# Quantised layer of an eight-layer kernel: gates' maxima from PSUM, the grid's clip on ScalarE, x's maximum in two parts, late constants inside the first MoE

## Chip, cores and metric

One Trainium2 chip, one NeuronCore. The metric is the device time of one execution in microseconds (us); lower is better.

## What is computed

The input `x` (8 batches of 128 tokens of 128 features, float32) runs through eight layers, each `x = x + f(layernorm(x))`: attention 0, a mixture of experts (MoE, 8 experts, 6 of them taken), attention 1, a **quantised gated layer**, a recurrent layer with matrix memory, a second MoE (16 experts), attention 2, and a ternary layer. The change lies in the quantised layer and in the first MoE. Of the reference, the quantised layer:

```python
def act_qdq(x):
    qmax = 2.0 ** (ACT_BITS - 1) - 1.0                      # ACT_BITS = 16
    scale = jnp.maximum(jnp.max(jnp.abs(x)) / qmax, 1e-12)  # one scale for the whole tensor
    return jnp.clip(jnp.round(x / scale), -qmax - 1.0, qmax) * scale
def fixed_qdq_u16(x):
    scale = 1.0 / 65536.0
    return jnp.clip(jnp.round(x / scale), 0.0, 65535.0) * scale
...
x = act_qdq(x)                                   # x: 8 x 128 tokens of 128, after a layer norm
up = act_qdq(x @ lpbq_dequant(w_up).T)           # 384 features
gate = act_qdq(x @ lpbq_dequant(w_gate).T)
sig = fixed_qdq_u16(jax.nn.sigmoid(gate))
gate = act_qdq(gate * sig)
o = act_qdq(gate * up)
return o @ lpbq_dequant(w_down).T
```

Each `act_qdq` needs the largest absolute value of a whole tensor before any element of it can be rounded. There are five: x, up, gate, gate * sig, and o.

## The kernel before

Five engine programs are written out by hand, one function per layer and engine, with the order within each engine fixed by the code and semaphores between engines (`names` lists those that count steps; `then_inc` counts up, `wait_ge` waits). `steps.mark` and `steps.settle` are a semaphore of an engine with itself: `settle` waits until all marked instructions have ended.

All 1024 tokens are on the chip. In the quantised layer activations stand feature-major: `XQ` is 128 x 1024, and `GA` (gate), `UP` (up) and `SG` (sigmoid) are three chunks (HQ = 3) of 128 x 1024. These and others are slots of one SBUF tensor, `arena` in the profile. Rounding to the nearest integer is an addition of MAGIC = 1.5 * 2**23 and a subtraction.

**The rounds.** Stage 0 is x, 1 the gate, 2 up, 3 gate * sig, 4 the product. In each, VectorE puts a maximum per partition into `colmax` (count `q_max`); TensorE's `spread(stage)` multiplies it into `MK`, a matmul of `col_max` with the identity ("the spread"; count `q_spread`); VectorE's `scale(stage)` takes the row maximum, scales it to `qs` and inverts it to `qr` (count `scale_ready`).

**x.** VectorE's `normalised` (L1071) writes each tile of 128 tokens once GpSimd has its `rstd`; `quantised` begins with the last two tiles, then reduces all of `xnF` (L1183). On GpSimd `late_constants` stands first in the layer, directly behind the last `rstd` of attention 1: ten memsets and a causal mask, for later layers and for the rounding.

**Gate and up.** Twelve matmuls of 128 x 512 (j = 0 to 5 gate, 6 to 11 up; two records each in the profile) go to six PSUM banks `QB`. ScalarE copies each bank to `GA` or `UP` (`evac_bank`, L855), and VectorE reduces a whole chunk from SBUF (`chunk_max`, L1197). The spread of the gate's maximum stands behind matmul j = 8. Once its scale is there, ScalarE does the first half of the rounding (`first_rounding`, L859, multiply and add MAGIC) for three chunks and VectorE the second (`finish_rounding`, L1211).

**Sigmoid and grid.** For each chunk ScalarE takes the sigmoid (L869), then times 65536 plus MAGIC (L872, rounding to the grid). VectorE takes the minimum with MAGIC + 65535 and removes MAGIC (L1231), multiplies by 1/65536 and the gate (L1233) and reduces (L1235). GpSimd rounds `UP` as soon as the scale of stage 2 is there (L597 and L599, three chunks). After the fourth spread TensorE runs `context_gates` (L2040), 32 matmuls for the recurrent layer, before the fifth spread.

**The first MoE.** q = 0 to 9 are five chunks (four routed, one shared) for each half of the tokens. TensorE does `gate_up(q)` and `down(q - 2)`, ScalarE the silu, VectorE the product with up (`HU`, L1637), GpSimd the product with the router's weights (`H`, L576), which `down` waits for. At q = 4 VectorE works out the second half's router weights (L1602 to L1627), which TensorE then transposes (L1974). From q = 6 GpSimd prepares keys and values of attention 1; at the end VectorE normalises its first tiles (`xn`, L1071).

## Time and profile before

| | |
|---|---|
| median of 3 runs | 452.33 us (450.67, 452.33, 454.93) |
| the profiled execution | 451.97 us, span 449.8 us |
| busy | TensorE 359.9 us (80%), VectorE 290.8 (65%), ScalarE 204.0 (45%), GpSimd 178.3 (40%) |
| mean granted TensorE clock | 0.883 of 2.4 GHz |

The span is the time between the first and the last instruction that the profile shows; the rest of an execution's time lies around it. PE is TensorE, DVE VectorE, ACT ScalarE, POOL GpSimd. L1071 is line 1071 of the kernel. A share of busy time says little here, since the engines take turns within each layer; the chain of waits and the timelines of single stretches say more.

### The profile page before, as it was taken

The page shows a single profiled execution, that of the slowest core. Times are in us where ns is not written, and L with a number is a line of the kernel's source. Part 1 is how long each engine was busy: PE and PEld are TensorE (multiplying, and loading weights), DVE is VectorE, ACT ScalarE, POOL GpSimd, SP SyncE. Part 2 cuts the span into 40 slices and gives each one's busy share as a digit, 9 for nine tenths or more (in the row PEclk, how much of TensorE's full clock was granted, in tenths as well). Part 3 has the DMA queues.
Part 4 walks back from the last instruction along what each step waited for, and adds up shares of the span by engine and source line. Part 5 has one row for each costly group of instructions (what it writes and reads, how often), then busy time and mean ns, then how long its engine had stood idle before and what let it go on. Part 6 is the DMA issues. An engine that isn't in the chain of part 4 may idle for free.

```text
span 449.8 us, 8759 instructions
## 1 busy us (share of the span) xinstructions
PE 359.9 (80%) x2918; PEld 237.5 (53%) x2918; DVE 290.8 (65%) x801; ACT 204.0 (45%) x416; POOL 178.3 (40%) x332
## 2 busy tenths in 40 slices
PE   6799968699789864945979977579999789868965
PEld 5365654456555543334978533346666556545353
DVE  3578855377677846588752776674256678758763
ACT  2356553243346541783303756234222346554575
POOL 3546731328265524026021065534448356633000
PEclk9699998699999996985998968568999999998965
DMA  6770001230000000000000000008273000000001
GB/s 167 208 152 1 3 2 30 65 86 7 3 1 1 2 2 1 1 0 0 1 0 1 2 0 0 3 3 160 25 143 46 0 1 1 4 2 0 0 1 47
DMA packets 20247, 13.23 MB, mean 29 GB/s; under 512 B 8409, under 2 KB 17006, under 8 KB 20206
## 3 DMA queue, kind: packets, MB, share of 16 engines
q1 hardware_dynamic: 20206, 12.70, 13.2%
q8 instruction: 24, 0.39, 0.4%
q14 instruction: 17, 0.14, 0.1%
HBM read 5.88 MB, written 0.52 MB: 14 GB/s over the span
## 4 chain that ended last, share of the span: by engine, by line
PE 42%; DVE 16%; issue 9%; ACT 9%; POOL 5%; POOLq 0%; DVEq 0%; ACTq 0%
PE bank_nat L1983 5%; PE bank_nat L1984 5%; PE bank_nat L1832 4%; PE bank_nat L1806 4%; PE bank L2040 3%; PE bank L1850 3%; ACT arena L736 3%; PE bank L1995 2%; PE bank_skq L1995 2%; POOL h_rstd L617 2%; DVE xn_all L1071 1%; PE bank_nat L1697 1%; DVE arena L1233 1%; DVE q_tok_max L1500 1%; DVE chunk_max L1197 1%
## 5 line engine op out<-in xcount | busy, mean ns | idle before, releaser
L1500 DVE TENSOR_REDUCE q_tok_max<-bank_nat 128x8 f32<-128x1024 f32 x48 | 56.5, 1218 | 13.9 <-PE bank_nat L1806 13.9
L576 POOL TENSOR_TENSOR arena<-arena,w_by_row 128x512 f32<-128x512 f32 x24 | 31.0, 1296 | 40.8 <-DMA w_by_row<-w_top_t 13.9
L1637 DVE TENSOR_TENSOR arena<-arena,bank_nat 128x512 f32<-128x512 f32 x24 | 16.5, 687 | 37.5 <-ACT arena L821 27.3
L821 ACT ACTIVATE arena<-bank_nat 128x512 f32<-128x512 f32 x28 | 16.7, 597 | 45.6 <-PE bank_nat L1984 45.6
L1806 PE MATMUL bank_nat<-arena,q_feat 32*128 32x512 f32 x192 | 28.3, 657 | 8.6 <-ACT arena L736 6.4
L1983 PE MATMUL bank_nat<-xn_group_feat,w_gate 128*128 128x512 f32 x56 | 33.5, 683 | 0.0
L1984 PE MATMUL bank_nat<-xn_group_feat,w_up 128*128 128x512 f32 x56 | 31.6, 649 | 0.0
L736 ACT ACTIVATE arena<-bank_nat 128x1024 f32<-128x1024 f32 x24 | 24.6, 1024 | 12.8 <-PE bank_skq L1832 12.8
L1832 PE MATMUL bank_nat<-arena 32*128 32x256 f32 x192 | 27.2, 399 | 2.5 <-DVE q_tok_max L1500 2.5
L509 POOL TENSOR_TENSOR arena<-k_feat,headmask 128x512 f32<-128x512 f32 x24 | 25.4, 1058 | 8.6 <-PE bank_nat L1806 6.7
L467 POOL TENSOR_TENSOR var_eps<-mean_var,eps_col 128x1 f32<-128x1 f32 x32 | 6.1, 191 | 56.6 <-DVE mean_var L1044 38.5
L1832 PE MATMUL bank_skq<-arena 32*128 32x256 f32 x192 | 27.2, 400 | 0.0
L1850 PE MATMUL bank<-arena,v_placed 128*32 128x128 f32 x768 | 25.9, 276 | 0.1
L736 ACT ACTIVATE arena<-bank_skq 128x1024 f32<-128x1024 f32 x24 | 24.4, 1019 | 0.0
L1697 PE MATMUL bank_nat<-ident 128*128 128x128 f32 x152 | 21.2, 304 | 2.3 <-POOL warm L456 2.3
L534 POOL COPY v_placed<-v_tok 128x64 f32<-128x64 f32 x48 | 9.9, 241 | 31.2 <-PE bank L1850 23.7
L1697 PEld LDWEIGHTS bank_nat<-ident 128*128 128x128 f32 x152 | 20.7, 221 | 2.3 <-POOL warm L456 2.3
L1850 PEld LDWEIGHTS bank<-arena,v_placed 128*32 128x32 f32 x768 | 19.5, 109 | 3.6 <-issue 2.3
L1832 PEld LDWEIGHTS bank_nat<-arena 32*128 32x128 f32 x192 | 16.8, 184 | 7.7 <-issue 7.1
L1984 PEld LDWEIGHTS bank_nat<-xn_group_feat,w_up 128*128 128x128 f32 x56 | 12.1, 216 | 16.2 <-issue 16.2
L912 ACT ACTIVATE arena<-bank_skq,a_tok 128x128 f32<-128x128 f32 x64 | 17.8, 378 | 6.1 <-PE bank_skq L2130 3.1
L1535 DVE TENSOR_TENSOR x_res<-x_res,bank 128x128 f32<-128x128 f32 x24 | 6.9, 287 | 19.8 <-PE bank L1874 13.8
(338 smaller groups left out, 928.6 us busy)
## 6 DMA issues: line engine op xcount, KB each, us to landing
w_by_row<-w_top_t SPq DMA_DIRECT2D x24, 256.0 KB, 4.5
x_res<-in_x_dram SPq DMA_DIRECT2D x2, 256.0 KB, 3.0
ctx_tok<-in_ctx_dram SPq DMA_DIRECT2D x2, 256.0 KB, 3.3
t_nat<-in_L_ffn_w_dram SPq DMA_DIRECT2D x2, 256.0 KB
w_gate<-in_L_ffn_Wg_dram SPq DMA_DIRECT2D x1, 512.0 KB, 4.1
w_up<-in_L_ffn_Wu_dram SPq DMA_DIRECT2D x1, 512.0 KB, 5.1
w_down<-in_L_ffn_Wd_dram SPq DMA_DIRECT2D x1, 512.0 KB, 4.4
w_gate<-in_L_ffn_w_gate_dram SPq DMA_DIRECT2D x1, 256.0 KB, 3.5
```

The costliest lines, as they stand in the source:

```text
L509: g.tensor_tensor(KM[:, k], kt, hm4[:, :].unsqueeze(2).to_broadcast([P, 4, P]), ALU.mult).then_inc(S["km_ready"], 1)
L576: g.tensor_tensor(H[:, Q % 2, :], HU[:, r % 2, :], WB[:, r % WB_SLOTS, :], ALU.mult).then_inc(S["h_ready"], 1)
L736: s.activation(flat(PTs[:, k, r]), [NAT[:, 0:1024], SKQ[:, :]][r], ACT.Exp, scale=ATT_SCALE).then_inc(S["exp_done"], 1)
L912: last = s.activation(DD[:, k, h, :], [OB, MK][st][:, j * P:(j + 1) * P], ACT.Exp, bias=T.at(atok, off)[:, h:h + 1])
L1500: v.tensor_reduce(top, sc, AX.X, ALU.max).then_inc(S["max_ready"], 1)
L1697: mm(bank[:, 0:P], ident[:, :], ident[:, :], start=True, stop=True)
L1806: mm(B[i][:, :], QT[rows, k, :], KM[rows, k].rearrange("p j k -> p (j k)"), start=True, stop=True).then_inc(S["s_done"], 1)
L1832: last = mm(B[4 * (i % 2) + i // 2][:, 2 * P * r:2 * P * (r + 1)], KL[rows, k, r], QZ[rows, r].rearrange("p j q -> p (j q)"), start=True, ...
L1850: last = mm(MY[32 * c:32 * c + 32, r * P:(r + 1) * P], VM[:, k, r, w:w + 32], PTs[:, k, r, 4 * i + c, :], start=(r == 0 and i == 0), stop= ...
L1983: mm(SC[Q % 2][:, :], Wg[m.m][:, c * P:(c + 1) * P], XT[:, gq, :], start=True, stop=True)
L1984: mm(PT[Q % 2][:, :], Wu[m.m][:, c * P:(c + 1) * P], XT[:, gq, :], start=True, stop=True).then_inc(S["gu_done"], 1)
L1995: last = mm(yb[:, t * P:(t + 1) * P], H[:, Q % 2, t * P:(t + 1) * P], Wd[m.m][:, c, :], start=(c == 0 and t == 0), stop=(c == m.routed), s ...
```

## The change

Four things. **x's maximum** is taken in two parts: seven tiles while the last one waits for its rstd, then the last tile, then the larger of the two. **The gates' maxima** are reduced by VectorE from the six PSUM banks (`gate_bank_max`), and ScalarE's copy of a gate bank waits for that (`gate_seen`); the spread of the gate's maximum stands behind j = 7. **The grid**: the gate is kept as minus gate / 65536 (`qs_gate`), the sigmoid takes a scale of -65536, and a third ScalarE pass, Relu of (MAGIC + 65535 - y), clips the grid; VectorE's minimum pass goes, and its product reads (s - 65535) times the gate. VectorE rounds the third gate chunk alone, and works out the scale of stage 2 ahead of the loop. **`late_constants(q)`** is called from GpSimd's `moe` for the first MoE, in five pieces at q = 4 to 8; of `HP` only the two padding columns are set.

```diff
         magic = sb("magic_col", [P, 1])
+        clip = sb("clip_col", [P, 1])
+        gate_max = sb("gate_max", [P, 2 * HQ])
+        qs_gate = sb("q_scale_gate", [P, 1])
...
-            def late_constants():
-                g.memset(GWP[:, :, :, :], 0.0)
-                g.memset(zeros[:, :], 0.0)
-                g.memset(NMCH[:, :, :], 0.0)
-                g.memset(negmagic[:, :], -MAGIC)
-                g.memset(magic[:, :], MAGIC).then_inc(consts, 1)
-                steps.mark(g.memset(VL[:, :, :, :], 0.0))
-                steps.mark(g.memset(CMASK[:, :, :], 0.0))
-                steps.mark(g.memset(half8[:, :], -0.5))
-                steps.mark(g.memset(HP[:, :, :, :], 0.0))
-                steps.settle()
-                steps.mark(g.memset(VL[:, :, :, 16:17], 1.0))
-
-                g.affine_select(out=CMASK[:, :, :], in_=CMASK[:, :, :], compare_op=ALU.is_ge, fill=NEG, base=0,
-                                pattern=[[0, 4], [1, P]], channel_multiplier=-1).then_inc(consts, 1)
+            def late_constants(q):
+                if q == 4:
+                    g.memset(GWP[:, :, :, :], 0.0)
+                elif q == 5:
+                    g.memset(zeros[:, :], 0.0)
+                    g.memset(negmagic[:, :], -MAGIC)
+                    g.memset(clip[:, :], MAGIC + 65535.0)
+                    steps.mark(g.memset(VL[:, :, :, :], 0.0))
+                elif q == 6:
+                    g.memset(NMCH[:, :, :], 0.0)
+                    g.memset(magic[:, :], MAGIC).then_inc(consts, 1)
+                elif q == 7:
+                    steps.mark(g.memset(CMASK[:, :, :], 0.0))
+                    steps.mark(g.memset(half8[:, :], -0.5))
+                    g.memset(HP[:, :, :, 0:P + 2:P + 1], 0.0)
+                elif q == 8:
+                    steps.settle()
+                    steps.mark(g.memset(VL[:, :, :, 16:17], 1.0))
+                    g.affine_select(out=CMASK[:, :, :], in_=CMASK[:, :, :], compare_op=ALU.is_ge, fill=NEG, base=0,
+                                    pattern=[[0, 4], [1, P]], channel_multiplier=-1).then_inc(consts, 1)
 
             def keys_by_head(a, T, off=0):
...
                         rstd_group(m.layer + 1, 0)
+                    if m.m == 0:
+                        late_constants(q)
...
             def quantised():
-                late_constants()
-
                 pool.wait_ge(S["scale_ready"], C + 3)
...
                     act.wait_ge(S["up_gate_done"], C + j + 1)
+                    if i == 0:
+                        act.wait_ge(S["gate_seen"], C + j + 1)
                     s.activation([GA, UP][i][:, c, 512 * h:512 * h + 512], QB[b][:, :], ACT.Copy).then_inc(S["bank_evac"], 1)
...
                 act.wait_ge(consts, 8)
                 act.wait_ge(S["scale_ready"], C + 2)
+                act.wait_ge(S["bank_evac"], C + 2 * HQ)
                 def sigmoid(c):
                     act.wait_ge(S["q_done_v"], C + c + 1)
-                    s.activation(SG[:, c, :], GA[:, c, :], ACT.Sigmoid).then_inc(S["sig_done"], 1)
-
-                    act.wait_ge(S["sig_done"], C + c + 1)
-                    s.activation(SG[:, c, :], SG[:, c, :], ACT.Identity, scale=65536.0, bias=magic[:, :]).then_inc(S["sig_ready"], 1)
+                    s.activation(SG[:, c, :], GA[:, c, :], ACT.Sigmoid, scale=-65536.0).then_inc(S["sig_done"], 1)
+                    act.wait_ge(S["sig_done"], C + 2 * c + 1)
+                    s.activation(SG[:, c, :], SG[:, c, :], ACT.Identity, scale=65536.0, bias=magic[:, :]).then_inc(S["sig_done"], 1)
+                    act.wait_ge(S["sig_done"], C + 2 * c + 2)
+                    s.activation(SG[:, c, :], SG[:, c, :], ACT.Relu, scale=-1.0, bias=clip[:, :]).then_inc(S["sig_ready"], 1)
 
                 for c in range(2):
                     first_rounding(c, GA[:, c, :], 1)
                     evac_bank(8 + 2 * c)
                     evac_bank(9 + 2 * c)
-                sigmoid(0)
-                first_rounding(2, GA[:, 2, :], 1)
-                sigmoid(1)
-                sigmoid(2)
+                for c in range(HQ):
+                    sigmoid(c)
                 setup_late()
 
                 for stage, src in ((3, SG), (4, UP)):
                     act.wait_ge(S["scale_ready"], C + stage + 1)
                     for c in range(1, HQ):
-                        first_rounding(2 * (stage - 3) + HQ + c - 1, src[:, c, :], stage)
+                        first_rounding(2 * (stage - 3) + c + 1, src[:, c, :], stage)
 
             def recurrent():
                 s.activation(warm[:, 1:2], warm[:, 0:1], ACT.Exp)
...
             def quantised():
-                for t in range(NT - 2, NT):
-                    steps.mark(normalised(3, xnF[:, t, :], Tile(t)))
+                def x_max(part, a, b):
+                    steps.mark(normalised(3, xnF[:, b - 1, :], Tile(b - 1)))
+                    steps.settle()
+                    steps.mark(v.tensor_reduce(chmax[:, 3, part:part + 1], xnF[:, a:b, :].rearrange("p t d -> p (t d)"), AX.X, ALU.max,
+                                               apply_absolute_value=True))
+
+                x_max(0, 0, NT - 1)
+                x_max(1, NT - 1, NT)
                 steps.settle()
 
...
-                v.tensor_reduce(colmax[:, 0:1], xnF[:, :, :].rearrange("p t d -> p (t d)"), AX.X, ALU.max,
-                                apply_absolute_value=True).then_inc(S["q_max"], 1)
+                v.tensor_reduce(colmax[:, 0:1], chmax[:, 3, 0:2], AX.X, ALU.max).then_inc(S["q_max"], 1)
                 scale(0)
...
-                def chunk_max(i, c):
-                    dve.wait_ge(S["bank_evac"], C + (8 + 2 * c if i else HQ + c + 1))
-                    steps.mark(v.tensor_reduce(chmax[:, i, c:c + 1], [GA, UP][i][:, c, :], AX.X, ALU.max,
-                                               apply_absolute_value=True))
+                def gate_bank_max(j):
+                    dve.wait_ge(S["up_gate_done"], C + j + 1)
+                    v.tensor_reduce(gate_max[:, j:j + 1], QB[j][:, :], AX.X, ALU.max, apply_absolute_value=True).then_inc(S["gate_seen"], 1)
+
+                def chunk_max(c):
+                    dve.wait_ge(S["bank_evac"], C + 8 + 2 * c)
+                    steps.mark(v.tensor_reduce(chmax[:, 1, c:c + 1], UP[:, c, :], AX.X, ALU.max, apply_absolute_value=True))
 
                 def all_max(i, stage):
                     steps.settle()
                     v.tensor_reduce(colmax[:, stage:stage + 1], chmax[:, i, :], AX.X, ALU.max).then_inc(S["q_max"], 1)
 
-                def whole_rounding(x, stage):
+                def whole_rounding(x, stage, back):
                     steps.mark(v.tensor_scalar(x, x, qr[:, stage:stage + 1], MAGIC, ALU.mult, ALU.add))
                     steps.settle()
-                    return v.tensor_scalar(x, x, -MAGIC, qs[:, stage:stage + 1], ALU.add, ALU.mult)
-
-                def finish_rounding(n, dst, stage):
+                    return v.tensor_scalar(x, x, -MAGIC, back, ALU.add, ALU.mult)
+
+                def finish_rounding(n, dst, back):
                     dve.wait_ge(S["first_rounded"], C + n + 1)
-                    return v.tensor_scalar(dst, QA[:, n % 2, :], -MAGIC, qs[:, stage:stage + 1], ALU.add, ALU.mult)
-
-                for c in range(HQ):
-                    chunk_max(0, c)
-                all_max(0, 1)
-                chunk_max(1, 0)
+                    return v.tensor_scalar(dst, QA[:, n % 2, :], -MAGIC, back, ALU.add, ALU.mult)
+
+                for j in range(2 * HQ):
+                    gate_bank_max(j)
+                dve.wait_ge(S["gate_seen"], C + 2 * HQ)
+                v.tensor_reduce(colmax[:, 1:2], gate_max[:, :], AX.X, ALU.max).then_inc(S["q_max"], 1)
                 scale(1)
                 dve.wait_ge(S["scale_ready"], C + 2)
-                finish_rounding(0, GA[:, 0, :], 1).then_inc(S["q_done_v"], 1)
-                chunk_max(1, 1)
-                finish_rounding(1, GA[:, 1, :], 1).then_inc(S["q_done_v"], 1)
-                chunk_max(1, 2)
+                steps.mark(v.tensor_scalar(qs_gate[:, :], qs[:, 1:2], -1 / 65536, None, ALU.mult))
+                chunk_max(0)
+                steps.settle()
+                finish_rounding(0, GA[:, 0, :], qs_gate[:, :]).then_inc(S["q_done_v"], 1)
+                chunk_max(1)
+                finish_rounding(1, GA[:, 1, :], qs_gate[:, :]).then_inc(S["q_done_v"], 1)
+                chunk_max(2)
                 all_max(1, 2)
+                whole_rounding(GA[:, 2, :], 1, qs_gate[:, :]).then_inc(S["q_done_v"], 1)
+                scale(2)
                 for c in range(HQ):
-                    if c == 1:
-                        finish_rounding(2, GA[:, 2, :], 1).then_inc(S["q_done_v"], 1)
-
                     dve.wait_ge(S["q_done_v"], C + c + 1)
                     dve.wait_ge(S["sig_ready"], C + c + 1)
                     sg = SG[:, c, :]
-                    steps.mark(v.tensor_scalar(sg, sg, MAGIC + 65535.0, -MAGIC, ALU.min, ALU.add))
-                    steps.settle()
-                    steps.mark(v.scalar_tensor_tensor(sg, sg, 1 / 65536, GA[:, c, :], ALU.mult, ALU.mult))
+                    steps.mark(v.scalar_tensor_tensor(sg, sg, -65535.0, GA[:, c, :], ALU.add, ALU.mult))
                     steps.settle()
                     steps.mark(v.tensor_reduce(chmax[:, 2, c:c + 1], sg, AX.X, ALU.max, apply_absolute_value=True))
-                    if c == 0:
-                        scale(2)
                 all_max(2, 3)
...
                     mm(QB[b][:, :], WQT[:, 1 - i, c, :], XQ[:, 512 * h:512 * h + 512], start=True, stop=True).then_inc(S["up_gate_done"], 1)
-                    if j == 8:
+                    if j == 7:
                         spread(1)
```

VectorE in the quantised layer, from the gate matmuls to the first rounding (`scale_ready` is the scale's count, `bank_evac` ScalarE's copies). Before:

```order
L1197 TENSOR_REDUCE chunk_max<-arena 128x1 [waits bank_evac] x3
L1202 TENSOR_REDUCE col_max<-chunk_max 128x1 [waits dve_step]
L1197 TENSOR_REDUCE chunk_max<-arena 128x1 [waits bank_evac]
L1169 TENSOR_REDUCE row_max_all<-bank_skq 128x1 [waits q_spread]
L1171 TENSOR_SCALAR q_scale<-row_max_all 128x1 [waits dve_step]
L1175 RECIPROCAL q_inv<-q_scale 128x1 [waits dve_step]
L1211 TENSOR_SCALAR arena<-arena,q_scale 128x1024 [waits first_rounded,scale_ready]
```

After:

```order
L1212 TENSOR_REDUCE gate_max<-bank_nat 128x1 [waits up_gate_done] x4
L1212 TENSOR_REDUCE gate_max<-bank_skq 128x1 [waits up_gate_done]
L1212 TENSOR_REDUCE gate_max<-bank 128x1 [waits up_gate_done]
L1234 TENSOR_REDUCE col_max<-gate_max 128x1 [waits gate_seen]
L1185 TENSOR_REDUCE row_max_all<-bank_skq 128x1 [waits q_spread]
L1187 TENSOR_SCALAR q_scale<-row_max_all 128x1 [waits dve_step]
L1191 RECIPROCAL q_inv<-q_scale 128x1 [waits dve_step]
L1237 TENSOR_SCALAR q_scale_gate<-q_scale 128x1 [waits scale_ready]
L1216 TENSOR_REDUCE chunk_max<-arena 128x1 [waits bank_evac]
L1229 TENSOR_SCALAR arena<-arena,q_scale_gate 128x1024 [waits first_rounded,dve_step]
```

The reduces read the banks and wait for the matmuls instead of the copies, and no reduce stands any more between the gates' maximum and `row_max_all`.

ScalarE, from the first sigmoid to the copies for attention 2 (`k_feat`). Before:

```order
L869 ACTIVATE arena<-arena 128x1024 [waits q_done_v]
L872 ACTIVATE arena<-arena,magic_col 128x1024 [waits sig_done]
L859 ACTIVATE arena<-arena,magic_col,q_inv 128x1024
L869 ACTIVATE arena<-arena 128x1024 [waits q_done_v]
L872 ACTIVATE arena<-arena,magic_col 128x1024 [waits sig_done]
L869 ACTIVATE arena<-arena 128x1024 [waits q_done_v]
L872 ACTIVATE arena<-arena,magic_col 128x1024 [waits sig_done]
L671 ACTIVATE k_feat<-bank_nat 128x512 [waits su_done] x2
```

After:

```order
L880 ACTIVATE arena<-arena 128x1024 [waits q_done_v]
L882 ACTIVATE arena<-arena,magic_col 128x1024 [waits sig_done]
L884 ACTIVATE arena<-arena,clip_col 128x1024 [waits sig_done]
L880 ACTIVATE arena<-arena 128x1024 [waits q_done_v]
L882 ACTIVATE arena<-arena,magic_col 128x1024 [waits sig_done]
L884 ACTIVATE arena<-arena,clip_col 128x1024 [waits sig_done]
L880 ACTIVATE arena<-arena 128x1024 [waits q_done_v]
L882 ACTIVATE arena<-arena,magic_col 128x1024 [waits sig_done]
L884 ACTIVATE arena<-arena,clip_col 128x1024 [waits sig_done]
L679 ACTIVATE k_feat<-bank_nat 128x512 [waits su_done] x2
```

One rounding with `q_inv` is gone, three passes with `clip_col` are in, and no table load stands among them.

GpSimd in the first MoE, from the first product with the router's weights (`w_by_row`). Before:

```order
L576 TENSOR_TENSOR arena<-arena,w_by_row 128x512 x6
L509 TENSOR_TENSOR arena<-k_feat,headmask 128x512
L576 TENSOR_TENSOR arena<-arena,w_by_row 128x512
L477 TENSOR_TENSOR var_eps_group<-mean_var_group,eps_col 128x4
L478 COPY mean<-mean_var_group 128x4
L480 TENSOR_TENSOR rstd<-var_eps_group,minus_half 128x4
L519 TENSOR_TENSOR arena<-k_feat,group_side 128x256
L521 TENSOR_TENSOR arena<-arena,minus_other_side 128x256
L576 TENSOR_TENSOR arena<-arena,w_by_row 128x512
```

After:

```order
L584 TENSOR_TENSOR arena<-arena,w_by_row 128x512 x4
L491 MEMSET gate_feat 128x768
L584 TENSOR_TENSOR arena<-arena,w_by_row 128x512
L493 MEMSET zeros 128x128
L494 MEMSET minus_magic 128x1
L495 MEMSET clip_col 128x1
L496 MEMSET v_placed_l 128x512
L584 TENSOR_TENSOR arena<-arena,w_by_row 128x512
L498 MEMSET nm_third_by_head 128x1024
L499 MEMSET magic_col 128x1
L517 TENSOR_TENSOR arena<-k_feat,headmask 128x512
L584 TENSOR_TENSOR arena<-arena,w_by_row 128x512
```

The memsets stand behind the products of q = 3, 5, 6 (and, further on, behind the rstd of q = 7 and the product of q = 8).

## Rows read from the trace of the kernel before

**Rows 1.** The page: part 4, chain by engine, and part 5, one group of instructions.

```profile
PE 42%; DVE 16%; issue 9%; ACT 9%; POOL 5%; POOLq 0%; DVEq 0%; ACTq 0%
...
L1500 DVE TENSOR_REDUCE q_tok_max<-bank_nat 128x8 f32<-128x1024 f32 x48 | 56.5, 1218 | 13.9 <-PE bank_nat L1806 13.9
```

**Rows 2.** Timeline of VectorE, 167 to 174 us: start, duration, line, operation.

```profile
167.66 0.32 DVE L1071 TENSOR_SCALAR xn_all<-x_res,mean,rstd 128x128 f32<-128x128 f32 x1
168.81 4.13 DVE L1071 TENSOR_SCALAR xn_all<-x_res,mean,rstd 128x128 f32<-128x128 f32 x1 [0.83 <-POOL rstd L470]
172.98 1.22 DVE L1183 TENSOR_REDUCE col_max<-xn_all 128x1 f32<-128x1024 f32 x1
```

**Rows 3.** Timeline of GpSimd, 168 to 174 us.

```profile
168.72 0.74 POOL L487 MEMSET gate_feat<- 128x768 f32 x1
...
171.47 1.40 POOL L495 MEMSET h_padded<- 128x1560 f32 x1
```

**Rows 4.** Timeline of VectorE, 183 to 189 us.

```profile
183.43 3.47 DVE L1197 TENSOR_REDUCE chunk_max<-arena 128x1 f32<-128x1024 f32 x3 [5.71 <-ACT arena L855]
...
187.01 1.21 DVE L1197 TENSOR_REDUCE chunk_max<-arena 128x1 f32<-128x1024 f32 x1
188.14 0.28 DVE L1169 TENSOR_REDUCE row_max_all<-bank_skq 128x1 f32<-128x128 f32 x1
```

**Rows 5.** Timeline of TensorE, 184 to 187 us.

```profile
184.30 2.74 PE L2081 MATMUL bank_nat<-arena,wq_feat 128*128 128x512 f32 x6
187.15 0.38 PE L2060 MATMUL bank_skq<-ident,col_max 128*128 128x128 f32 x1
```

**Rows 6.** Timeline of ScalarE, 185 to 196 us.

```profile
188.90 1.24 ACT L859 ACTIVATE arena<-arena,magic_col,q_inv 128x1024 f32<-128x1024 f32 x1 [2.09 <-DVE q_inv L1175]
...
193.09 1.07 ACT L869 ACTIVATE arena<-arena 128x1024 f32<-128x1024 f32 x1
194.19 1.15 ACT L872 ACTIVATE arena<-arena,magic_col 128x1024 f32<-128x1024 f32 x1
195.24 1.23 ACT L859 ACTIVATE arena<-arena,magic_col,q_inv 128x1024 f32<-128x1024 f32 x1
```

**Rows 7.** Timeline of GpSimd, 199 to 210 us.

```profile
199.34 2.05 POOL L597 TENSOR_SCALAR arena<-arena,q_inv 128x1024 f32<-128x1024 f32 x1 [25.67 <-DVE q_inv L1175]
```

**Rows 8.** Timeline of VectorE, 195 to 208 us.

```profile
195.44 0.69 DVE L1231 TENSOR_SCALAR arena<-arena 128x1024 f32<-128x1024 f32 x1 [0.79 <-ACT arena L872]
196.17 1.23 DVE L1233 SCALAR_TENSOR_TENSOR arena<-arena 128x1024 f32<-128x1024 f32 x1
...
205.12 2.01 DVE L1233 SCALAR_TENSOR_TENSOR arena<-arena 128x1024 f32<-128x1024 f32 x1
```

**Rows 9.** Timeline of all engines, 208 to 220 us.

```profile
208.63 0.79 PE L2060 MATMUL bank_skq<-ident,col_max 128*128 128x128 f32 x2 [5.05 <-DVE col_max L1202]
...
218.44 0.21 DVE L1257 TENSOR_SCALAR col_max<-w_max,q_scale 128x1 f32<-128x1 f32 x1
...
219.57 0.49 PE L2060 MATMUL bank_skq<-ident,col_max 128*128 128x128 f32 x2
```

**Rows 10.** Windows: busy us and instructions by engine, granted clock (PEclk), DMA.

```profile
208.00:209.00 1.00, 0.37 (x1) 0.37 (x2) 0.54 (x2) 0.00 (x0) 0.90 (x2) 0.50 0.00 0
...
215.00:216.00 1.00, 1.00 (x12) 1.00 (x11) 1.00 (x2) 0.00 (x0) 0.00 (x0) 1.00 0.00 0
```

**Rows 11.** Timeline of all engines, 109 to 115 us.

```profile
109.75 2.05 DVE L1071 TENSOR_SCALAR xn<-x_res,mean,rstd 128x128 f32<-128x128 f32 x2
...
110.39 1.32 POOL L576 TENSOR_TENSOR arena<-arena,w_by_row 128x512 f32<-128x512 f32 x1
...
114.59 2.05 PE L1995 MATMUL bank<-w_down,arena 128*128 128x128 f32 x16
```

**Rows 12.** Timeline of all engines, 90 to 94 us.

```profile
90.87 0.79 DVE L1612 TENSOR_TENSOR probs_pad<-r_exp,r_rec 128x32 f32<-128x32 f32 x1
...
93.67 0.66 PE L1974 MATMUL bank_skq<-ident,w_top_copies 128*128 128x128 f32 x4 [0.45 <-DVE w_top_copies L1627]
```

10 lines of the change are left out of this document (5 added, 5 removed).

## The prediction

> **What bounds the kernel now.** I read the page first: TensorE holds 42% of the chain that ended last, VectorE 16%, ScalarE 9% [rows 1]. So no engine's total decides; each stage has its own bound. The change touches two stages, the first MoE (about 76 to 117 us) and the quantised layer (168 to 230 us), so I read the chain and then the engines' timelines there.
>
> The quantised layer is five rounds of one pattern: VectorE finds a maximum, TensorE spreads it over the partitions, VectorE makes a scale, and only then can the tensor be rounded. Almost nothing crosses a round, so a microsecond before a spread is a microsecond of the kernel. The five spreads start at 174.25 (0.05 behind the reduce in [rows 2]), 187.15 [rows 5], 194.71, 208.63 and 219.57 us [rows 9]. The reader is to see in VectorE's timeline that the last `normalised` step of this layer takes 4.13 us [rows 2], while the same instruction takes 0.32 us just ahead of it; and that GpSimd starts its late constants at 168.72 and runs them without a gap until 172.87 [rows 3]. VectorE's instruction ends 0.07 us after that gap: it stood behind the whole run of memsets.
>
> **The head of the layer.** Without the memsets behind the last rstd (ends 168.77), the order is: tile 6 normalised until 167.98; the maximum of seven tiles; tile 7 normalised; its maximum; the maximum of two columns. A TENSOR_REDUCE is 1.22 us for 1024 elements and 0.28 for 128 [rows 2, 4], so 1.04 ns per element: seven tiles (896) cost 1.09 and end at 169.1. Tile 7 follows, 0.32 to 169.45, its maximum 0.28 to 169.75, the last one 0.16 to 169.95. TensorE is free (its transposes end at 168.6), so the spread starts at 170.0 instead of 174.25. **Gain 4.25 us.**
> The wait lasted over nine memsets. The Trainium skill ("SBUF — State Buffer", section "Who interferes with whom") says that VectorE in its two-port mode and GpSimd take a shared pair of ports for one whole instruction while the other stands still. By that, VectorE would have come in behind the first memset, near 169.5, and this term would be 0.8; the trace disagrees (172.94), and the measurement decides.
>
> **The gates' maxima.** Before, VectorE reads each gate chunk from SBUF after ScalarE has copied it: three reduces end at 186.9, the all-maximum at 187.1, the spread starts at 187.15, and VectorE, inside the first `chunk_max` of the up half, reads it only at 188.14 [rows 4]. After, it reduces each bank as its matmul ends. A PSUM read costs the same as an SBUF one (1218 ns for 1024, [rows 1]), so 512 elements cost 0.69 against 0.86 us from one bank's matmul to the next [rows 5]: it keeps up. In coordinates of before, the sixth gate matmul ends at 184.46, its maximum at 185.2, q_max at 185.4. The spread now stands one matmul earlier, behind the eighth, which ends near 186.1, so TensorE's order and not q_max sets it: 186.05, result at 186.55. VectorE is free then; its three small steps (0.66) give the scale at 187.2 against 188.8. ScalarE's new wait for `gate_seen` lets its copies of banks 3 to 5 end 0.6 to 1.2 us later, at 185.85 for bank 5, still ahead of the seventh matmul's copy; behind it in the queue stand the first rounding at 187.3 and, on TensorE, matmul 8, which needs bank 2: all there in time. **Gain 1.6 us.**
>
> **The sigmoid round.** Count from the first rounding's start (188.90 before [rows 6]). ScalarE runs rounding 0, two copies, rounding 1, two copies, and sigmoid 0 at +4.2, as now. Then a chunk costs 1.10 from sigmoid to grid, 1.19 from grid to clip, 1.05 from clip to the next sigmoid, the clip priced at the 1.15 us of the grid pass that it is nearest to [rows 6] (bounds: 1.05 of the sigmoid, 1.24 of the rounding). Three chunks of 3.34 end at +14.35, where the present grid passes end at +13.25. One rounding leaves ScalarE, three clips come.
> VectorE now does the third gate chunk itself, two passes of 0.7 to 0.75 (the nearest row has 0.69 [rows 8]), and the scale of the up half at +7.9 instead of +10.3, so GpSimd's six passes (from 199.34 now [rows 7]) start 2.5 us earlier as well. In the loop VectorE loses the pass of 0.69 to 1.46 us and keeps the product (1.23 free, 2.01 against a GpSimd pass [rows 8]) and the reduce of 1.22. It is now always done ahead of ScalarE: chunk 2's clip ends at +14.35, the product runs to +15.6 free or +16.4 against GpSimd, the reduce and the all-maximum take 1.45. The spread starts at +17.1 to +17.85; GpSimd is likely in its fourth pass then, so I take +17.4. Now it is +19.73. **Gain 2.3 us (1.9 to 2.65).**
> The grid pass is 1.15 us on ScalarE and the pass it replaces 0.69 on VectorE when undisturbed. The Trainium skill ("ScalarE: Activation LUTs", "Rules for kernel authors") sends maximum and minimum to VectorE, which speaks against this step; judged pass by pass it would make this term a loss of 1.1 instead of a gain, but the chain in this round goes through VectorE.
> No table load stands between the passes of the changed ScalarE order.
>
> **Behind it.** From the fourth spread on, nothing is changed, and two chains run to the fifth: VectorE's ends at 218.65, TensorE's gate matmuls at 219.57 [rows 9]. TensorE starts them at half clock (0.50, 1.2 GHz), having waited for 5.05 us, and is at 2.4 GHz by 215 [rows 10]. In the changed kernel it waits some 1.7 us there instead. If the clock is higher earlier, VectorE's chain caps the gain at 0.9; if not, it is 0. **I take 0.5.**
>
> **The first MoE.** The memsets are spread over q = 4 to 8. The product H on GpSimd is done some 3 us ahead of the `down` that needs it (for q = 8 at 111.71 against 114.59 [rows 11]). NMCH and magic (1.0 us) put H of q = 7 at 104.9 instead of 104.58, CMASK and its like (0.7) H of q = 8 at 111.0; both are covered, and without that cover they would cost up to 1.7. The later keys and values have 1.7 us of idle ahead of the next step. No DMA moves: the spreads of w wait on other products.
> GWP's memset (0.74 [rows 3]) comes directly behind the H of q = 3, and there VectorE's `probs_pad`, two SBUF inputs, already takes 0.79 instead of 0.19 us since it stands behind H; from it the chain goes to `w_top_copies` and to TensorE, which waits 0.45 for it [rows 12]. If VectorE also stands behind the memset, this costs 0.74; if not, 0. The nearest row is the one of the head, which stood behind them all: **cost 0.7 us.**
> At 109.75 two `xn` normalisations take 2.05 us together and end where GpSimd's product does [rows 11], against 0.32 for such a one alone, and the chain goes through them. GpSimd is shifted by 0.4 to 0.7 there: they may end 0.8 earlier or 0.8 later. I take 0. The smaller memset of HP has no one behind it.
>
> **Sum.** 4.25 + 1.6 + 2.3 + 0.5 - 0.7 = 7.95 us. The profiled execution took 451.97, so 444.0; the median of three is 0.36 above it: **444.4 us**. With every open term at its good end (2.65, 0.9, 0, and 0.8 gained at the `xn`) it is 442.1, at its bad end (1.9, 0, 0.74, and 0.8 lost) 446.1.
>
> **Rivals.**
> - The memset of GWP holds up nobody: 443.7. Against it speaks the 4.13 us row; for it, that this row is of another kind of VectorE instruction (one input, not two). The Trainium skill ("SBUF — State Buffer", "Who interferes with whom") has a two-input instruction contend only with a GpSimd instruction that reads SBUF, which a memset doesn't; no row of this trace has that pair. Chance 0.25.
> - Everything at its good end, 442.1: 0.06.
> - The gates' maxima bring nothing, because the spread behind the eighth matmul or the held copies make the scale as late as now: 446.0. For it: the spread's place, not q_max, is already the bound. 0.11.
> - The memsets only change their victim: behind each H of the MoE a run without a wait joins it, and VectorE stands behind both. All of it on the chain (the run of 4.15 us [rows 3] without HP's 1.40, and some 0.85 for the ones, the mask and the small new pieces: 3.6 instead of 0.7) gives 447.3. Against: only two places of that stretch have VectorE waiting. 0.12.
> - Slower: the half clock at which TensorE comes out of a wait, as at 208 [rows 10], stays through the twelve up and gate matmuls, which now come 4 us sooner after the last wait. Each would take 1.71 instead of 0.86: 6.9 us for the eight ahead of the spread and some 2.8 behind: 454.1. It decides once 9 of 12 are slow. Against: now the clock is back at full before the first of them. 0.04.
> - My forecast: 0.42.
>
> A change of 1% (4.5 us) is about what a measurement of this kernel can tell from none. Faster by more than that is below 447.8, which holds the forecast, the first three rivals and part of the fourth: 0.87. Same 0.10, slower 0.03. The range is 441.8 to 448.3: the bounds of the terms, widened up to the rivals at 446 and 447.3 and by the scatter of the runs shown.
>
> **What would show it.** The last `normalised` of the layer at about 0.32 us, and the first spread near 170.7 (170.0 and the 0.7 from the MoE). Reduces of 0.69 us, one behind each gate matmul. Then the distances between spreads: first to second 12.9 now and 11.8 after; second to fourth 21.5 now and 18.4 to 19.1 after; fourth to fifth 10.9 now and 10.0 to 10.9 after. In the MoE, `probs_pad` at 1.5 us says that the memset blocks it, at 0.8 that it doesn't. I would be wrong through a clip pass of over 1.3 us, a clock that falls inside the twelve matmuls, or a `down` that waits for H.

## The result: 439.4 us, below the forecast's range, and what repeats made of it

| | before | after |
|---|---|---|
| first comparison, median of 4 runs each | 451.50 us (450.50 to 454.93) | 439.38 us (439.19 to 446.34) |
| ratio, 95% interval | | 0.9736 [0.9697, 0.9776] |
| profiled execution, its span | 451.97, 449.8 us | 439.53, 437.7 us |
| mean granted clock of TensorE | 0.883 | 0.927 |
| the same two kernels compared again, twice | | 0.9779 [0.9685, 0.9874]; 0.9885 [0.9815, 0.9956] |
| all executions of this study | median 451.2 us (445.8 to 457.9, 88 runs) | median 443.1 us (439.0 to 447.8, 14 runs) |

The change makes the kernel faster: all three intervals lie below 1. Whether it is faster by more than 2% is not settled, since the first interval lies below 0.98, the second spans it and the third lies above. The forecast was 444.4 us, 441.8 to 448.3; the first comparison lies under that range, the pooled median of 443.1 inside it. The ratios leave out single executions far above the fastest of their kernel; the lists and the pooled medians leave out none. The experiments ran on four chips, and the pooled medians mix them.

**The profile after.** The page shows the same picture as [rows 1], since most of the kernel is untouched:

```profile
PE 41%; DVE 13%; ACT 10%; issue 9%; POOL 5%; DMA 1%; POOLq 0%; SPq 0%; DVEq 0%; ACTq 0%
...
L1516 DVE TENSOR_REDUCE q_tok_max<-bank_nat 128x8 f32<-128x1024 f32 x48 | 56.5, 1218 | 13.3 <-PE bank_nat L1822 13.2
```

The head of the layer on VectorE (timeline; compare [rows 2]). The last `normalised` takes 0.34 us; the reduce of seven tiles (1.09) stands ahead of it, and two short reduces follow:

```profile
167.01 1.09 DVE L1175 TENSOR_REDUCE chunk_max<-xn_all 128x1 f32<-128x896 f32 x1
168.01 0.34 DVE L1081 TENSOR_SCALAR xn_all<-x_res,mean,rstd 128x128 f32<-128x128 f32 x1
168.38 0.29 DVE L1175 TENSOR_REDUCE chunk_max<-xn_all 128x1 f32<-128x128 f32 x1
168.71 0.15 DVE L1199 TENSOR_REDUCE col_max<-chunk_max 128x1 f32<-128x2 f32 x1
```

The gates' maxima and the sigmoid round on VectorE (compare [rows 4, 8]). The reduces keep up with the banks (0.17 us idle ahead of each), and in the round VectorE now waits for ScalarE (0.83), where it was the late one:

```profile
175.04 0.69 DVE L1212 TENSOR_REDUCE gate_max<-bank_nat 128x1 f32<-128x512 f32 x1 [2.65 <-PE bank_nat L2097]
...
179.33 0.69 DVE L1212 TENSOR_REDUCE gate_max<-bank 128x1 f32<-128x512 f32 x1 [0.17 <-PE bank L2097]
180.05 0.16 DVE L1234 TENSOR_REDUCE col_max<-gate_max 128x1 f32<-128x6 f32 x1
...
189.76 1.23 DVE L1251 SCALAR_TENSOR_TENSOR arena<-arena 128x1024 f32<-128x1024 f32 x1
...
196.36 1.23 DVE L1251 SCALAR_TENSOR_TENSOR arena<-arena 128x1024 f32<-128x1024 f32 x1 [0.83 <-ACT arena L884]
```

ScalarE (compare [rows 6]): the first rounding, and the last sigmoid, grid and clip passes; the clip costs 1.15:

```profile
182.03 1.24 ACT L869 ACTIVATE arena<-arena,magic_col,q_inv 128x1024 f32<-128x1024 f32 x1 [0.34 <-issue]
...
192.86 1.04 ACT L880 ACTIVATE arena<-arena 128x1024 f32<-128x1024 f32 x1
193.93 1.15 ACT L882 ACTIVATE arena<-arena,magic_col 128x1024 f32<-128x1024 f32 x1
195.11 1.15 ACT L884 ACTIVATE arena<-arena,clip_col 128x1024 f32<-128x1024 f32 x1
```

GpSimd in the round (compare [rows 7]): the first pass of each chunk starts 0.11 to 0.16 us behind VectorE's product and is the one that takes longer, 2.05 to 2.11, where the second pass takes 1.12:

```profile
189.92 2.05 POOL L605 TENSOR_SCALAR arena<-arena,q_inv 128x1024 f32<-128x1024 f32 x1 [22.15 <-DVE q_inv L1191]
192.07 1.12 POOL L607 TENSOR_SCALAR arena<-arena,q_scale 128x1024 f32<-128x1024 f32 x1
```

TensorE's spreads (compare [rows 5, 9]): the first, second, fourth and fifth start at 168.91, 180.84, 199.09 and 209.17.

```profile
168.91 0.80 PE L2076 MATMUL bank_skq<-ident,col_max 128*128 128x128 f32 x2 [1.13 <-DVE col_max L1199]
...
180.84 0.39 PE L2076 MATMUL bank_skq<-ident,col_max 128*128 128x128 f32 x2
...
199.09 0.80 PE L2076 MATMUL bank_skq<-ident,col_max 128*128 128x128 f32 x2 [1.11 <-DVE col_max L1220]
199.68 8.73 PE L2056 MATMUL bank<-ctx_feat,gate_feat 128*72 128x128 f32 x64
...
209.17 0.49 PE L2076 MATMUL bank_skq<-ident,col_max 128*128 128x128 f32 x2 [0.18 <-DVE col_max L1273]
```

The first MoE at q = 4, all engines (compare [rows 12]): GWP's memset begins at 90.40 behind H, and `probs_pad` ends at 90.51 all the same; TensorE waits 0.45, as before:

```profile
89.19 1.27 POOL L584 TENSOR_TENSOR arena<-arena,w_by_row 128x512 f32<-128x512 f32 x1 [5.15 <-PE bank_skq L2011]
...
89.88 0.63 DVE L1628 TENSOR_TENSOR probs_pad<-r_exp,r_rec 128x32 f32<-128x32 f32 x1
90.40 0.74 POOL L491 MEMSET gate_feat<- 128x768 f32 x1
...
92.51 0.66 PE L1990 MATMUL bank_skq<-ident,w_top_copies 128*128 128x128 f32 x4 [0.45 <-DVE w_top_copies L1643]
```

**Where the 12.1 us of span went.** From these rows and those of before: the entry (from the start of the span to `probs_pad` of q = 4) 1.0, from there to the last rstd 0.0, the head (last rstd to first spread) 5.48 to 1.14, first spread to first rounding 14.65 to 13.12, first rounding to fourth spread 19.73 to 17.06, fourth to fifth 10.94 to 10.08, and behind it 230.23 to 228.53. The entry and the last two hold no changed code, so 3.6 us of the 12.1 need another reason.

### The profile page after: what moved, and what is told of

It is laid out like the page before. It is cut to its first block, busy times and chain, and to the rows that moved or that the text cites. A ratio compares the mean times of both kernels' runs of the same rounds, so it can differ in the third digit from the quotient of the medians.

```text
span 437.7 us, 8773 instructions
## 1 busy us (share of the span) xinstructions
PE 353.4 (81%) x2918; PEld 235.7 (54%) x2918; DVE 284.4 (65%) x805; ACT 206.3 (47%) x418; POOL 176.3 (40%) x333
## 4 chain that ended last, share of the span: by engine, by line
PE 41%; DVE 13%; ACT 10%; issue 9%; POOL 5%; DMA 1%; POOLq 0%; SPq 0%; DVEq 0%; ACTq 0%
PE bank_nat L1999 5%; PE bank_nat L2000 5%; PE bank_nat L1848 4%; PE bank_nat L1822 4%; PE bank L1866 3%; ACT arena L744 3%; PE bank L2011 3%; PE bank_skq L2011 2%; POOL h_rstd L625 2%; PE bank_nat L1713 1%; PE bank L2056 1%; PE bank_nat L2097 1%; DMA w_by_row<-w_top_t 1%; DVE q_tok_max L1516 1%; DVE xn L1081 1%
## 5 line engine op out<-in xcount | busy, mean ns | idle before, releaser
L829 ACT ACTIVATE arena<-bank_nat 128x512 f32<-128x512 f32 x28 | 16.7, 598 | 41.5 <-PE bank_nat L2000 41.4
L1999 PE MATMUL bank_nat<-xn_group_feat,w_gate 128*128 128x512 f32 x56 | 30.8, 634 | 0.0
L2000 PE MATMUL bank_nat<-xn_group_feat,w_up 128*128 128x512 f32 x56 | 30.1, 621 | 0.0
L2011 PEld LDWEIGHTS bank_skq<-w_down,arena 128*128 128x128 f32 x112 | 15.3, 201 | 11.1 <-POOL arena L584 5.9
```

The source lines that it names most:

```text
L1999: mm(SC[Q % 2][:, :], Wg[m.m][:, c * P:(c + 1) * P], XT[:, gq, :], start=True, stop=True)
L2000: mm(PT[Q % 2][:, :], Wu[m.m][:, c * P:(c + 1) * P], XT[:, gq, :], start=True, stop=True).then_inc(S["gu_done"], 1)
L2011: last = mm(yb[:, t * P:(t + 1) * P], H[:, Q % 2, t * P:(t + 1) * P], Wd[m.m][:, c, :], start=(c == 0 and t == 0), stop=(c == m.routed), s ...
```

## Experiments

Stage lengths (us) of one profile of each run; "head" is the last rstd to the first spread, "gates" on to the first rounding, "round" on to the fourth spread, "rest" all behind the fifth. "Fall" is how long the first spread started behind the moment at which TensorE's granted clock fell to half, "back" how long after the spread it stood at full again, both from the records of the granted clock (full is 2.4 GHz, half 1.2). The rest is good to 0.05 us, since spans are given to a tenth. The timed ratio is to the kernel before, timed beside each run. A row of stages is one execution, and a median that of all executions of its run.

| run | median us (n) | ratio [95%] | head | gates | round | 4th to 5th | rest | fall | back |
|---|---|---|---|---|---|---|---|---|---|
| before | 452.33 (3) | | 5.48 | 14.65 | 19.73 | 10.94 | 230.23 | 7.3 | 3.0 |
| e13, before again | 449.97 (8) | 1.0005 [0.995, 1.006] | 2.22 | 17.45 | 19.73 | 10.08 | 227.93 | 4.1 | 9.6 |
| e14, before again | 451.43 (1) | | 5.48 | 17.25 | 19.74 | 10.08 | 228.03 | 7.9 | 9.2 |
| after | 439.38 (4) | 0.9736 [0.970, 0.978] | 1.14 | 13.12 | 17.06 | 10.08 | 228.53 | 3.5 | 3.3 |
| e12, after again | 442.14 (4) | 0.9779 [0.969, 0.987] | 1.14 | 13.01 | 17.07 | 10.07 | 228.84 | 3.7 | 3.1 |
| e18, after again | 444.88 (6) | 0.9885 [0.982, 0.996] | 1.14 | 15.80 | 17.06 | 10.08 | 232.21 | 4.1 | 9.7 |
| e1 | 447.78 (10) | 0.9974 [0.993, 1.002] | 1.69 | 17.33 | 19.75 | 10.08 | 227.96 | 4.3 | 9.3 |
| e2 | 440.93 (4) | 0.9827 [0.974, 0.991] | 1.47 | 13.83 | 17.07 | 10.08 | 228.19 | 3.5 | 3.3 |
| e3 | 448.17 (6) | 0.9895 [0.980, 0.999] | 1.14 | 13.41 | 20.47 | 10.08 | 233.51 | 2.9 | 3.9 |
| e4 | 443.83 (4) | 0.9891 [0.981, 0.997] | 1.14 | 14.44 | 17.07 | 10.93 | 230.31 | 3.3 | 3.5 |
| e5 | 440.40 (4) | 0.9789 [0.973, 0.985] | 1.14 | 13.44 | 17.06 | 10.09 | 228.22 | 3.1 | 3.7 |
| e8 | 442.84 (4) | 0.9865 [0.981, 0.993] | 1.15 | 13.31 | 18.28 | 10.88 | 230.12 | 3.4 | 3.4 |
| e17 | 443.99 (6) | 0.9891 [0.984, 0.995] | 1.15 | 13.19 | 16.63 | 10.13 | 229.79 | 3.4 | 3.4 |
| e6 | 450.33 (8) | 1.0003 [0.997, 1.004] | 2.07 | 17.72 | 19.75 | 10.89 | 230.15 | 4.3 | 9.3 |
| e7 | 449.82 (8) | 0.9997 [0.995, 1.004] | 2.21 | 17.04 | 19.74 | 10.94 | 230.31 | 4.9 | 8.7 |
| e9, 1 product | 442.03 (4) | 0.9770 [0.968, 0.986] | 1.34 | 13.03 | 17.06 | 10.08 | 228.57 | 3.8 | 3.1 |
| e10, 2 products | 441.81 (4) | 0.9801 [0.974, 0.987] | 1.67 | 12.92 | 17.06 | 10.08 | 228.73 | 3.9 | 2.9 |
| e15, 4 products | 444.41 (10) | 0.9904 [0.985, 0.996] | 2.32 | 15.33 | 17.06 | 10.09 | 228.82 | 4.9 | 8.7 |
| e16, 8 products | 444.59 (4) | 0.9864 [0.980, 0.993] | 3.62 | 13.51 | 17.06 | 10.28 | 229.50 | 5.7 | 4.7 |
| e11, 13 products | 446.70 (10) | 0.9878 [0.983, 0.992] | 5.24 | 12.97 | 17.06 | 10.08 | 228.58 | 7.2 | 3.0 |

### The parts of the change

**e1: the constants alone, on the kernel before.**

```diff
-                late_constants()
...
+                    if m.m == 0:
+                        late_constants(q)
```

> The kernel before with one part of the change: the late constants moved into the first MoE, and only the padding columns of HP set. Theory (the terms are local to the layer, and what the measured 12 us have over their sum of 9.4 is where TensorE's half-clock stretches fall): the last normalised step falls from 4.13 to 0.35 us, the first spread comes 3.8 us earlier, time 447.7 us, probs_pad near 0.65 to 0.8 us, and the part behind the fifth spread as long as before within what its granted clock explains. Rival (moving the constants also shortens the MoE or the later layers by itself): another 2.7 us, 445.0.

The head fell by 3.8 us as expected, but the gates' stage grew by 2.7, since TensorE ran its transposes and the first gate matmuls at half clock. In this execution most of the gain was given back behind it. Against the two other profiles of before (19.67 and 22.73 for head and gates, here 19.02) it is 0.7 to 3.7. The timing leaves the worth of this part open as well: the ratio, 0.9974, says none, but it leaves out three executions of before (454.4 to 455.5); with them the medians are 447.78 here, as the theory had it, and 451.26 for before.

**e2: the change without the move.** The diff is that of e1 with its signs turned, on the kernel after.

> The changed kernel with the late constants back at the head of the quantised layer, all of HP set. Theory: VectorE reduces seven tiles while the memsets run, then its last normalised step waits for their end; the first spread comes 4.7 us behind the last rstd instead of 1.14, so 3.6 us slower than the changed kernel, 443.0. Rival (the two-part maximum already hides the memsets): within 0.5 us of the changed kernel, 439.5 to 440.

The theory's loss of 3.6 us did not come: 440.93 and 0.9827 lie among after's own 439.38 to 444.88 and 0.9736 to 0.9885. The row that had been held for 4.13 us took 0.67 beside the same memsets; x's rounding paid instead, 1.46 for the 0.48 of after. That the maximum in two parts is the reason, as the rival says, is not shown, since the unchanged kernel before also has an execution in which the row was let in early (e13, below). With e1, no run shows in the total what moving the constants is worth. VectorE, timeline:

```profile
167.50 0.67 DVE L1077 TENSOR_SCALAR xn_all<-x_res,mean,rstd 128x128 f32<-128x128 f32 x1
...
170.28 1.46 DVE L1202 TENSOR_SCALAR xn_all<-xn_all,q_inv 128x512 f32<-128x512 f32 x1
```

**e3: the clip back on VectorE.**

```diff
-                    s.activation(SG[:, c, :], SG[:, c, :], ACT.Relu, scale=-1.0, bias=clip[:, :]).then_inc(S["sig_ready"], 1)
...
+                    steps.mark(v.tensor_scalar(sg, sg, MAGIC + 65535.0, -MAGIC, ALU.min, ALU.add))
```

> The changed kernel with the clip of the grid back on VectorE for all three chunks (a minimum pass ahead of the product), ScalarE with two passes a chunk. Theory (VectorE and GpSimd stand in each other's way in this round): from the first rounding to the fourth spread 19 to 20 us instead of 17.06, so 2 to 3 us slower, 441.4 to 442.4. Rival (a pass belongs where it is cheapest, 0.69 on VectorE against 1.15 on ScalarE): ScalarE ends 1.1 us earlier and the time is 438.3 to 439.4.

The round grew by 3.4 us, to 20.47: the theory's mechanism, and beyond its 19 to 20. That is one execution, of 451.48 us, near the top of its six (443.8 to 452.7); the total does not tell, with a ratio of 0.9895 beside after's 0.9736 to 0.9885. e3 keeps the rest of the round's change (the third gate chunk rounded by VectorE, GpSimd's passes sooner) and is still 0.7 longer than before's 19.73, so the round's gain hangs on the clip. VectorE pays twice, for the clip (1.46 in one chunk) and because its product now comes behind GpSimd's pass (2.02 for 1.23). The clip pass costs ScalarE 1.15 a chunk and saves VectorE 1.4 to 2.3 (pass and slower product together). VectorE, timeline:

```profile
193.98 2.02 DVE L1251 SCALAR_TENSOR_TENSOR arena<-arena 128x1024 f32<-128x1024 f32 x1
...
197.18 1.46 DVE L1249 TENSOR_SCALAR arena<-arena 128x1024 f32<-128x1024 f32 x1
198.67 2.02 DVE L1251 SCALAR_TENSOR_TENSOR arena<-arena 128x1024 f32<-128x1024 f32 x1
```

**e4: the gates' maxima back on SBUF, the spread behind j = 8.**

```diff
-                for j in range(2 * HQ):
-                    gate_bank_max(j)
...
+                    steps.mark(v.tensor_reduce(chmax[:, 0, c:c + 1], GA[:, c, :], AX.X, ALU.max, apply_absolute_value=True))
```

> The changed kernel with the gates' maxima back from SBUF in three reduces behind ScalarE's copies, the spread behind matmul 8, no wait of ScalarE for VectorE. Theory: first spread to first rounding 14.65 us as before instead of 13.12, so 1.5 us slower, 440.9. Rival (the copies held back by the new wait eat the gain): 439.4.

The gates' stage took 14.44, 1.3 to 1.4 more than in after and e12, near the 1.5 of the theory. The run undoes the reads from PSUM, the place of the spread and ScalarE's wait together, so it doesn't say which of them brings the gain.

**e5, e8, e17: can the changed kernel be bettered?** e5 asks for the second spread behind the seventh gate matmul (`if j == 6`). e8 does that and puts chunk 0's clip on VectorE; e17 leaves the spread where after has it, puts chunk 0's clip on VectorE, and adds

```diff
                 pool.wait_ge(S["scale_ready"], C + 3)
+                pool.wait_ge(S["clipped"], C + 1)
```

> The kernel after, with the layer's first spread asked for behind the seventh gate matmul and no longer behind the eighth. Theory: in the kernel after, VectorE has q_max ready at 180.21 and TensorE's own order holds the spread back to 180.84, so the first spread comes 0.6 us earlier (first spread to first rounding as in after, second spread from first 12.5 to 12.6 from the head's side) and the time is 0.6 us less, 438.8. Rival: GpSimd's or VectorE's last gate maximum is what the spread's consumer waits for anyway, and the eighth gate matmul now stands behind the spread; the time is 439.4 or up to 0.7 more.

> The kernel after with the spread behind the seventh matmul, and chunk 0's clip alone back on VectorE as a TENSOR_SCALAR; the other chunks keep the ScalarE pass. Theory: VectorE waits 0.82 and 0.83 us for ScalarE's pass in the sigmoid round of after, so ScalarE has one 1.15 us pass too many; with it gone from the first chunk the first rounding to the fourth spread falls from 17.06 by 0.8 to 16.2, and with the earlier spread the time is 438.0. Rival: VectorE's TENSOR_SCALAR is held by GpSimd's passes as in the run with all clips on VectorE (20.47 for 17.06), one chunk of eight costs 0.4 us, and the time is 439.2 to 439.8.

> The kernel after with chunk 0's clip on VectorE, as in the run with the first clip there, the first spread left where after has it, and GpSimd's first pass on the up half held until that clip is done, so that VectorE's product of chunk 0 starts ahead of it. Theory: in after the product takes 1.23 us because it starts 0.16 us ahead of GpSimd's pass, which then takes the wait (2.05); in the run with the first clip on VectorE GpSimd was ahead and the products took 2.02, 2.00, 1.98. With the order of after and one ScalarE pass of 1.15 less, the first rounding to the fourth spread takes 15.9 to 16.7 instead of 17.06, and the time is 0.4 to 1.1 us under after's. Rival: from the second chunk on the two engines' passes drift and GpSimd is ahead again, products of 2.0 us, 17.5 to 18.3, the time 0.5 to 1.2 over.

e5: the second spread came 0.4 us sooner behind the first (11.56 for 11.93) and the first rounding no sooner (13.44): its rival, with 440.40 us a little above the rival's 439.4 to 440.1. e8: the round took 18.28, 1.2 more than after's for the rival's 0.4. Its clip took an undisturbed 0.69, but the three products ran at 2.02, 2.00 and 1.98 behind GpSimd's passes. The earlier spread is not the reason, since e5 has it and a round of 17.06. e17 held GpSimd back, and the first two products took 1.23 and 1.22, the third 1.91. The round is 16.63, 0.4 shorter than after's, within its theory's 15.9 to 16.7. In the total that is not to be seen: 443.99, and 444.88 for after (e18), timed beside it. VectorE and GpSimd in e8, chunk 1; then VectorE in e17, and the GpSimd pass beside its second product:

```profile
193.15 2.00 DVE L1260 SCALAR_TENSOR_TENSOR arena<-arena 128x1024 f32<-128x1024 f32 x1
...
192.96 1.12 POOL L605 TENSOR_SCALAR arena<-arena,q_inv 128x1024 f32<-128x1024 f32 x1
```

```profile
191.39 1.23 DVE L1259 SCALAR_TENSOR_TENSOR arena<-arena 128x1024 f32<-128x1024 f32 x1
...
193.79 1.22 DVE L1261 SCALAR_TENSOR_TENSOR arena<-arena 128x1024 f32<-128x1024 f32 x1
...
196.17 1.91 DVE L1261 SCALAR_TENSOR_TENSOR arena<-arena 128x1024 f32<-128x1024 f32 x1
...
193.70 2.20 POOL L608 TENSOR_SCALAR arena<-arena,q_scale 128x1024 f32<-128x1024 f32 x1
```

In that last pair GpSimd's pass is shown starting 0.09 us ahead of the product, and yet it is GpSimd's pass that takes longer. With starts this close, the order does not tell which of the two waits.

### The hold of VectorE

**e6** puts a wait for the last memset ahead of the next at six of the eight places between the nine (the first among them); **e7** puts a product of two SBUF tiles ahead of the held row.

```diff
+                dve.wait_ge(rstd_ready, NT * 3 + NT)
+                v.tensor_tensor(hw[:, :], xnF[:, 0, :], xnF[:, 1, :], ALU.mult)
```

> The kernel before, with its nine memsets in the layer's head each waiting for the end of the one ahead. Theory: VectorE's last normalised row was held 4.13 us because the nine memsets followed each other without a gap; with a gap it gets in behind the one that runs when it arrives, takes 0.5 to 1.5 us, and the head falls from 5.48 to 2.5 to 3.5 us, the time by 2 to 3 us to about 449. Rival: VectorE is held as long as any memset is queued, gap or none; the row takes 4.1 to 4.6 us and the time is the same as before or 0.4 us more.

> The kernel before, with one added product of two SBUF tiles (1 x 512 per partition, an operation of two inputs, its result overwritten later) between the head's last two normalised rows, behind the same wait. Theory: the memsets hold an operation on VectorE with one SBUF input (the row's 4.13 us) and not one with two; the product then takes 0.25 to 0.9 us though the memsets run, and the row behind it is held 3.3 to 4.1. Rival: whatever VectorE has next is held; the product itself takes 3.5 to 4.2 us and the row behind it 0.32.

e6's row took 0.73 us, and e7's product 0.29 beside the memset, its row 0.66. Neither run settles what it was made for, since the unchanged kernel does the same in e13 (0.87), and in e14 not (4.14). VectorE and GpSimd in e7, then in e13, then in e14:

```profile
169.19 0.29 DVE L1164 TENSOR_TENSOR h_weighted<-xn_all 128x128 f32<-128x128 f32 x1 [0.83 <-POOL rstd L470]
169.40 0.66 DVE L1071 TENSOR_SCALAR xn_all<-x_res,mean,rstd 128x128 f32<-128x128 f32 x1
...
169.11 0.74 POOL L487 MEMSET gate_feat<- 128x768 f32 x1
```

```profile
169.23 0.87 DVE L1071 TENSOR_SCALAR xn_all<-x_res,mean,rstd 128x128 f32<-128x128 f32 x1 [0.83 <-POOL rstd L470]
...
169.14 0.74 POOL L487 MEMSET gate_feat<- 128x768 f32 x1
```

```profile
168.66 4.14 DVE L1071 TENSOR_SCALAR xn_all<-x_res,mean,rstd 128x128 f32<-128x128 f32 x1 [0.83 <-POOL rstd L470]
...
168.57 0.74 POOL L487 MEMSET gate_feat<- 128x768 f32 x1
```

In both, the row was issued 0.09 us behind the first memset's start. In one it came in behind that memset, in the other behind all nine. What decides is open; the arrival, as far as the trace resolves it, doesn't. What e7 does show is one case: a two-input product beside a running memset, at its own 0.29. As the row behind it was not held for long either, that doesn't say whether a product would be let in where such a row is held.

### The clock at the gate matmuls, and how far a kernel repeats

**e13, e14** are the kernel before unchanged, **e12, e18** the kernel after.

> The kernel before, unchanged, profiled a second time. Theory: the layer's stages repeat to 0.2 us where the same hold occurs (head 5.48, first rounding 14.65 behind the first spread, 19.73 to the fourth), while the entry and what lies behind the fourth spread differ by up to 4 us with where the half clock falls: q=4's softmax between 89 and 94, fourth to fifth spread 10.1 or 10.9, the rest 228 or 230. Rival: entry and end repeat as well (90.87, 10.94, 230.23), and then their 1.0, 0.9 and 1.7 us belong to the change.

> The kernel before, profiled a third time; the same numbers as for the second. The hold of VectorE's last normalised row over all nine memsets (4.13 us) recurs by the theory that its arrival 0.09 us behind the first memset's start is fixed by the same signal; by the rival it is let in at a boundary in some executions (0.67 as in the two runs in which it came 0.3 us after the memset's start), and the head is then 1.7 to 2.2.

> The kernel after once more, unchanged, beside the kernel before in the same minutes. Theory: the layer's stages are 9.4 us shorter, and the other 2.7 us of the one profiled pair fell ahead of and behind the layer by where TensorE's stretches at half clock lay in each; over many executions the ratio is 0.976 to 0.980 (10 us), and the layer's stages repeat to 0.1 us (head 1.14, 13.1, 17.06, 10.08) while the entry to the fourth MoE quarter scatters between 89.3 and 93.7. Rival: the whole 12 us belong to the change, ratio 0.973 or less.

> The kernel after, unchanged, profiled a third time beside it. Theory: head 1.14, 13.0 to 13.1, 17.06, 10.08 repeat, since its first spread always comes early enough for the full clock; the ratio to the kernel before is 0.976 to 0.980. Rival: in some execution the clock comes back late here too, and 13.1 becomes 15.3 or more.

The round repeats to 0.01 us in both kernels. Nothing else in the kernel before does: the head is 5.48, 2.22, 5.48, the gates 14.65, 17.45, 17.25, the fourth to fifth spread 10.94, 10.08, 10.08, the rest 230.2, 227.9, 228.0. The entry to q = 4 is 90.9, 91.5 and 90.8 us, in after 89.9, 89.1 and 89.0, and in the other kernels, made from before or from after, 89.3 to 94.0; the code ahead of it is the same in all. e18 refutes the theory that after's early spread always gets the full clock. TensorE in after, in e18 and in e14: the transposes of x's second half take 0.63 at full clock and 1.09 at half; the first eight records of gate matmuls (four matmuls) take 3.60 at full clock and 5.46 with the first four or five at half:

```profile
173.51 0.63 PE L2086 MATMUL bank<-ident,xn_all 128*128 128x128 f32 x4 [0.78 <-ACT arena L858]
173.97 3.60 PE L2097 MATMUL bank_nat<-arena,wq_feat 128*128 128x512 f32 x8
```

```profile
173.34 1.09 PE L2086 MATMUL bank<-ident,xn_all 128*128 128x128 f32 x4 [0.78 <-ACT arena L858]
174.22 5.46 PE L2097 MATMUL bank_nat<-arena,wq_feat 128*128 128x512 f32 x8
```

```profile
174.10 0.80 PE L2060 MATMUL bank_skq<-ident,col_max 128*128 128x128 f32 x2 [5.47 <-DVE col_max L1183]
...
179.09 1.09 PE L2070 MATMUL bank<-ident,xn_all 128*128 128x128 f32 x4 [0.78 <-ACT arena L850]
```

Windows of after (172.5 to 176) and of e18 (172 to 176), the same stretch of the stage, with PEclk 1.00 and 0.50:

```profile
172.50:176.00 3.50, 2.72 (x12) 1.45 (x10) 0.80 (x2) 2.41 (x3) 0.00 (x0) 1.00 0.02 5
```

```profile
172.00:176.00 4.00, 3.22 (x10) 1.82 (x9) 0.00 (x0) 2.11 (x3) 0.00 (x0) 0.50 0.01 4
```

**e9, e10, e15, e16, e11: nothing but a delay of the first spread**, by 1, 2, 4, 8 and 13 products on VectorE, on the kernel after:

```diff
-                steps.settle()
+                for _ in range(n):
+                    steps.mark(v.tensor_tensor(hw[:, :], xnF[:, 0, :], xnF[:, 1, :], ALU.mult))
+                    steps.settle()
```

> The kernel after with one added product of two SBUF tiles (128x128, 0.29 us) on VectorE ahead of the reduce that gives q_max: nothing but a delay of the layer's first spread by about 0.33 us. In the runs so far TensorE came back to the full clock before the gate matmuls where the head (end of the last rstd to the first spread) took 1.14 to 1.47 us, and only within them where it took 1.69 to 2.21. Theory (the length of the head decides it): at 1.47 this one stands at the edge and should still get the full clock; first spread to first rounding stays 13.1 to 13.9 and the time is 0.3 us over after, 439.7 to 440.5. Rival (the order of VectorE's work in the head decides it, not its length): the same numbers here.

> The same with two products, the head 1.14 + 0.66 = 1.8 us. Theory: the spread comes too late for the clock, TensorE works through the transposes and the first gate matmuls at half clock, first spread to first rounding grows from 13.1 to 17 (the 17.0 to 17.7 of the three runs with 1.69 to 2.21), and 0.7 us of delay cost 4 to 5 us: 443.5 to 444.5. Rival: the delay costs its own 0.7 us, 13.1 stays, 440.1; the 17 us of those three runs were due to the memsets or the single maximum over x that they shared with the kernel before.

> The same with thirteen products, the head 1.14 + 4.3 = 5.4 us, which is that of the kernel before. Theory: as in the kernel before the clock is back by the transposes' end, first spread to first rounding is 13.1 to 13.5, and the time is 4.3 us over after, 443.7: within 0.5 us of what two products cost. Rival: every delay is paid once, 439.4 + 4.3 = 443.7 here too, but then two products give 440.1; what tells them apart is this run's distance to that one.

> The kernel after with four products ahead of q_max, head 1.14 + 1.2 = 2.3 us. Theory (the clock returns late where the first spread comes more than about 4 us behind its fall: 4.28, 4.3 and 4.9 in the three runs that lost it, 3.5 to 3.9 in those that kept it): this spread comes 4.4 to 4.6 behind the fall, first spread to first rounding grows from 13.0 to 15.5 or more, and the time is 442.5 to 444.5. Rival (the single maximum over x or the memsets of the kernel before made those three lose it): 13.0 stays and the time is 1.2 us over after, 440.6.

> The same with eight products, head 3.6 us. Theory: the spread comes 5.7 us behind the fall, between the 4.9 of a run that lost the clock until the gate matmuls and the 7.3 of the one with thirteen products that had it back by then; first spread to first rounding 14 to 16. Rival: 13.0, the time 2.5 us over after, 442.

A first spread 3.5 us behind the clock's fall found the full clock back by the gate matmuls. So did e9's at 3.8 and e10's at 3.9, the latter against what was expected of a head of 1.67 us; the head's length alone is not what counts. At 4.9 (e15) the clock came back 8.7 us behind the spread and the stage grew by 2.3. At 5.7 (e16) it lay between, at 7.2 (e11) all was well again. With four products the head and the gates took 17.65 us, with eight 17.13, with thirteen 18.21: four of delay cost as much as eight. e15's profile holds neither memsets nor the single maximum, so neither is needed for the loss, against what e10's rival had held. That the delay made the loss in e15 is not shown by it alone: e18 has no delay and lost the clock too, with 16.95 us for head and gates. The medians from two products on, 441.8, 444.4, 444.6 and 446.7, go the same way, with ratios whose intervals overlap between neighbours; those of four and eight, 0.9904 and 0.9864, also overlap that of the undelayed e18.

Over all profiles in the table: where the spread started up to 3.9 us behind the fall, "back" is 2.9 to 3.9 (ten profiles); at 4.1 to 4.9 it is 8.7 to 9.7 (six); further out 4.7, 3.0, 3.0 and 9.2. These are observations of this stage, one execution each; the rule behind them is open.

## Why the prediction missed

**Which cause was right.** The head, the gates' maxima and the sigmoid round are where the kernel gained, by the mechanisms named, and in the sizes named: 4.34 us for 4.25, 1.53 for 1.6, 2.67 for 2.3 (just over its bound of 2.65). Between the two profiled executions they come to 8.5 us of the 12.1. Of the head's 4.34, 3.8 come with the move of the memsets (5.48 to e1's 1.69) and 0.55 with the maximum in two parts (1.69 to 1.14). But the hold behind this term is one of two cases: in e13 the unchanged kernel has a head of 2.22, by which the term is 1.1, near the 0.8 that the prediction gave for a row that comes in behind the first memset, and set aside. What steadies the gain is that e13's clock came back late: head and gates together take 20.13, 19.67 and 22.73 us in before, and 14.26, 14.15 and 16.95 in after.

**The sigmoid round, its gain sized 0.4 too small.** The forecast let the last product run to some +16.0, counting part of a GpSimd pass in its way; it ended at +15.56. In after VectorE's product starts 0.11 to 0.16 us ahead of GpSimd, whose pass takes longer instead, so the product takes 1.23 each time. e8 and e17 bear out that the order decides it, down to about a tenth of a us: 1.98 to 2.02 with GpSimd 0.2 us and more ahead, 1.23 with VectorE ahead. The Trainium skill ("ScalarE: Activation LUTs", "Rules for kernel authors") sends maximum and minimum to VectorE; in this round that costs e3's 3.4 us.

**The first MoE: cost 0.7, measured 0.** This step failed, and the first rival held: `probs_pad` took 0.63 and ended while the memset ran. In all 14 profiled executions with the memset there it took 0.63 to 0.82, in the six without it 0.63 to 0.79. From it to the last rstd are 77.90 us before and 77.89 after; over three profiles each, 77.80 and 78.03. The two `xn` of [rows 11] took 2.11 for 2.05, the 0 that was taken. The forecast took its price from the row of the one-input instruction. The Trainium skill ("SBUF — State Buffer", "Who interferes with whom") has two-input instructions contend only with a GpSimd instruction that reads SBUF, and by that the term is 0; the trace agrees (e7's product 0.29 beside the memset).

**Behind it: 0.5, measured 0.86, and not due to the change.** The forecast let a shorter wait of TensorE give back clock there. But the kernel before takes the same 10.08 in e13 and e14 as after does, with its own longer round, so 10.94 was the draw of one execution.

**What the sum could not hold.** With the terms as measured, 8.5 us off 452.33 is 443.8; the first comparison had 439.4. The step that failed here is the base of the sum: it took what one execution of before paid outside the terms (the entry, and 241.2 us behind the fourth spread) as the kernel's own. Unchanged, the kernel before paid 238.0 and 238.1 there in e13 and e14, and after 238.6, 238.9 and 242.3: of the 2.6 us by which the two profiles differ there, nothing is left. And the range took in the scatter of three runs (4.3 us), where both kernels scatter by 9 to 12. The first four runs of after held three of its fastest (439.2 to 439.5), and the later ten a median of 444.7. All 14 have 443.1, which is 8.1 us under before's 451.2, and 1.3 below the forecast and inside its range. So the number missed through the single execution's clock, a short sample, the MoE's 0.7 and the round's 0.4. That 8.1 is close to the sum's 7.95 is in part luck: the sum held a cost of 0.7 that did not come and a gain of 0.5 that is not the change's. What remains uncertain is the kernel's true median, between the comparisons' ratios of 0.974 and 0.989.

**The slower rival** (the half clock stays through the gate matmuls) was given 0.04 and 454.1. It is real, but it is no matter of before against after: it struck in two of three profiles of before and in one of three of after, and costs 2.3 to 2.8 us. It lasts through the transposes and some two gate matmuls (four or five records), not twelve: in e14 the gate matmuls start 1.0 us later behind the first spread than in before (5.87 for 4.89), and the rest is lost within them. It is also why, in their profiles, e1, e6 and e13 shortened the head by 3.3 to 3.8 us and lost 2.7 to 3.1 of it in the gates' stage. The forecast took one favourable execution, in which the clock was back before the first gate matmul, for a property of the stage.

## What to carry to other kernels

Profile the kernel before a second and a third time before making a sum against it: stages that repeat to 0.01 us (the sigmoid round) can be priced from one execution, stages in which TensorE comes out of a wait cannot, and each needs a price at either clock. Where VectorE and GpSimd both work on SBUF in a steady round, ask which of them starts first, since here that one mostly ran free and the other paid; one added wait swapped them for two chunks of three (e17). A gain just ahead of TensorE's restart is safe only once the work behind it has been seen at full clock in several executions.

## What the runs showed of the hardware

- The same VectorE instruction, issued 0.09 us behind the start of the same GpSimd memset, was held 4.13, 4.14 and 0.87 us in three executions of one kernel. The Trainium skill ("SBUF — State Buffer", "Who interferes with whom") has one engine stand still for one whole instruction of the other; by that 0.87 is right, and two of three traces disagree.
- With a delay of 1.2 us ahead of a spread, head and gates took 3.4 us more than in after's first profile, with one of 2.5 they took 2.9 more; TensorE's granted clock was back 8.7 us behind the spread in the first and 4.7 in the second. One execution each, and e18, with no delay, took 2.7 more (back after 9.7).
- Chunk-wide products of VectorE took 1.23 us when started 0.11 to 0.16 us ahead of GpSimd's TENSOR_SCALAR (after) and 1.98 to 2.02 when started 0.2 to 0.5 behind it (e8); GpSimd's first pass of a chunk took 2.05 to 2.11 when it came second and 1.11 to 1.49 when it came first. At 0.09 behind (e17) the product still ran free, at 1.22.
